# A feed-forward layer and its router in one program, with its products in half-precision parts

## The edit

The router's stage and the feed-forward layer become one block, written out without loops. The row norms, transposes and router products of the first six chunks (of 256 rows) come ahead of the first hidden product; those of the other seven are placed between the products of the first four chunks. The transposed rows, `w1`, `w2` and the Gelu values are each split into a high and a low f16 part, and each f32 product becomes three f16 products (high x high, high x low, low x high), summed in PSUM; scales from the norms of the weights keep the parts in range. The steps of the router's choice are replaced by others (`max` over rows of 64, counts by products with a step matrix) and are spread over chunks 4 to 7; the gated additions follow from chunk 8 on. The experts' weights are read once here for their norms (squares on ACT); the peaks, the splitting and the store of the parts are gone from this stage. `mean_aggregation` reads the f32 weights instead of stored parts and splits them there, the high part on ACT and the low part on DVE, an expert for every three tiles; its loops are written out, and three of its double buffers become single.

```diff
-W_PEAK = float(2 ** 14)
...
+        norm = RowNorm(nc, ctx, sem, "r0_ln", stats)
+        h = sb("r0_h", [P, 2, 2, D])
+        hT = [sb(f"r0_hT{u}", [P, KD, CH]) for u in range(4)]
+        HT = [sb(n, [P, KD, NP], F16) for n in ("HT_hi", "HT_lo")]
+        rw = sb("r0_w", [P, KD, E0])
+        w1, w2 = sb("w1", [P, KD, F0]), sb("w2", [P, MF, D])
+        w1p = [sb(n, [P, KD, F0], F16) for n in ("w1_hi", "w1_lo")]
+        w2p = [sb(n, [P, MF, D], F16) for n in ("w2_hi", "w2_lo")]
...
+        Gp = [[sb(f"G_{n}{u}", [P, MF, CH], F16) for n in ("hi", "lo")] for u in range(2)]
...
+        def fronts(c):
+            first = AHEAD + 2 * c
+            return range(min(first, NCH), min(first + 2, NCH))
...
-            def weights(e, u):
-
-                if not isinstance(e, int) or e < E1:
-                    wait(sp, parts_ready, e - 1)
-                    sp.dma_start(stage[u][:, :], dram["eW1"][:, ds(e, 1), :].rearrange("p e n -> p (e n)")
-                                 ).then_inc(stage_in[u], 16)
-                if not isinstance(e, int) or e > 0:
-                    sp.wait_ge(parts_ready, e)
-                    sp.dma_start(dram["w1_parts"][:, ds(e - 1, 1), :].rearrange("p e n -> p (e n)"),
-                                 parts[1 - u][:, :, :, :].rearrange("p k h n -> p (k h n)")
-                                 ).then_inc(parts_stored[1 - u], 16)
-
-            steps(sp, weights, 2, E1, E1 + 1)
...
-            def share_peak(e, u):
-
-                settled(pool, peak_waits, (peak_ready, e + 1))
-                pool.dma_start(dram["peaks"][ds(e, 1), :].rearrange("e p -> p e"), peak[u][:, :]).then_inc(peak_out, 16)
-
-                settled(pool, peak_waits, (peak_out, 16 * (e + 1)))
-                pool.dma_start(peaks[u][:, :], dram["peaks"][ds(e, 1), :].to_broadcast([P, P])).then_inc(peak_in[u], 16)
-
-            steps(pool, share_peak, 2, E1, E1)
...
-            def hidden_part(c, u, m):
-                b = m // 2
-
-                if m % 2 == 0:
-                    wait(pe, active, MF * c + m - 2)
+            def turn(q):
+                pe.wait_ge(h_done, 2 * q + 2)
+                wait(pe, hT_ready, q - 1)
+                wait(pe, lo_ready, q - 1)
                 for k in range(KD):
-                    mm = nc.tensor.matmul(psH[b % 2][:, (m % 2) * CH:(m % 2 + 1) * CH], w1[:, k, m * P:(m + 1) * P],
-                                          HT[:, k, ds(c * CH, CH)], start=(k == 0), stop=(k == KD - 1))
+                    for s in range(2):
+                        mm = nc.tensor.transpose(psT[q % 2][:, (2 * k + s) * P:(2 * k + s + 1) * P],
+                                                 h[:, q % 2, s, k * P:(k + 1) * P], ident[:, :])
+                mm.then_inc(turned, 1)
+
+            def route(q):
+                pe.wait_ge(hT_ready, q + 1)
+                wait(pe, L_taken, q - 1)
+                for s in range(2):
+                    for k in range(KD):
+                        mm = nc.tensor.matmul(psR[q % 2][:, s * E0:(s + 1) * E0], hT[q % 4][:, k, s * P:(s + 1) * P], rw[:, k, :],
+                                              start=(k == 0), stop=(k == KD - 1))
+                mm.then_inc(routed, 1)
+
+            def hidden_part(c, b):
+                wait(pe, active, 4 * c + b - 1)
+                for m in (2 * b, 2 * b + 1):
+                    terms = [(0, 0), (0, 1), (1, 0)]
+                    for n, (left, right) in enumerate(terms):
+                        for k in range(KD):
+                            mm = nc.tensor.matmul(psH[b % 2][:, (m % 2) * CH:(m % 2 + 1) * CH],
+                                                  w1p[left][:, k, m * P:(m + 1) * P],
+                                                  HT[right][:, k, c * CH:(c + 1) * CH], start=(n == 0 and k == 0),
+                                                  stop=(n == len(terms) - 1 and k == KD - 1))
                 mm.then_inc(hidden, 1)
 
-            def output_part(c, u, s):
-                pe.wait_ge(active, MF * (c + 1))
-                wait(pe, y_copied, 2 * c + s - 1)
-                for m in range(MF):
-                    mm = nc.tensor.matmul(psY[s][:, 0:D], G[u][:, m, s * P:(s + 1) * P], w2[:, m, :],
-                                          start=(m == 0), stop=(m == MF - 1))
-                mm.then_inc(y_done, 1)
-
-            def iteration(c, u):
-
-                if not isinstance(c, int) or c < NCH:
-                    for m in range(MF):
-                        hidden_part(c, u, m)
-                if not isinstance(c, int) or c > 0:
-                    for s in range(2):
-                        output_part(c - 1, 1 - u, s)
-
-            pe.wait_ge(w1_in, 32)
-            iteration(0, 0)
-            pe.wait_ge(w_in, 32)
-            iteration(1, 1)
-            for c in range(2, 6):
-                iteration(c, c % 2)
-
-            pe.wait_ge(r_in, 48)
-            pe.wait_ge(chosen_ready, 1)
-            for stationary in (tri, ones):
-                if stationary is ones:
-                    pe.wait_ge(before_ready, 1)
-                for c in range(RC):
-                    flat = chosen[:, :, :].rearrange("p t e -> p (t e)")
-                    mm = nc.tensor.matmul(psC[:, c, 0:W], stationary[:, :], flat[:, c * W:(c + 1) * W],
-                                          start=True, stop=True)
-                mm.then_inc(counted, 1)
-            with pe.Fori(6, NCH - 2, 2) as c:
-                for u in range(2):
-                    iteration(c + u, u)
-            for c in range(NCH - 1, NCH + 1):
-                iteration(c, c % 2)
+            def output_part(c, b):
+                s, half = b // 2, b % 2
+                pe.wait_ge(G_lo, 4 * c + 2 * half + 2)
+                if b == 0:
+                    wait(pe, y_taken, c - 1)
+                for m in range(4 * half, 4 * half + 4):
+                    for n, (left, right) in enumerate(((0, 0), (0, 1), (1, 0))):
+                        mm = nc.tensor.matmul(psY[c % 2][:, s * D:(s + 1) * D], Gp[c % 2][left][:, m, s * P:(s + 1) * P],
+                                              w2p[right][:, m, :], start=(m == 0 and n == 0),
+                                              stop=(m == MF - 1 and n == 2))
+                if b == 3:
+                    mm.then_inc(y_done, 1)
+
...
+            turn(0)
+            turn(1)
+            pe.wait_ge(r_in, 16)
+            route(0)
+            turn(2)
+            route(1)
+            pe.wait_ge(unit_set, 3)
+            pe.wait_ge(squared, 3)
+            nc.tensor.matmul(psY[0][:, 0:3], unit[:, :], squares[:, 0:3], start=True, stop=True).then_inc(summed, 1)
+            for q in range(3, AHEAD):
+                turn(q)
+                route(q - 1)
+            pe.wait_ge(w_lo, 1)
+            pe.wait_ge(c_in, 64)
+            for c in range(NCH + 1):
+                for b in range(4):
+                    if c < NCH:
+                        if b == 0:
+                            pe.wait_ge(lo_ready, c + 1)
+                        hidden_part(c, b)
+                    for q in fronts(c):
+                        if b == 1:
+                            turn(q)
+                        if b == 2:
+                            route(q - 1)
+                    if c == (NCH - AHEAD + 1) // 2 and b == 0:
+                        route(NCH - 1)
+                    if c > 0:
+                        if c == 1 and b == 0:
+                            pe.wait_ge(w_lo, 2)
+                        output_part(c - 1, b)
+                    if c == 6 and b == 1:
+                        column_counts()
+                    if c == 7:
+                        row_counts(b)
...
+            def front(q):
+                act.wait_ge(turned, q + 1)
+                wait(act, routed, q - 3)
+                nc.scalar.copy(hT[q % 4][:, :, :].rearrange("p k n -> p (k n)"), psT[q % 2][:, :]).then_inc(hT_ready, 1)
+                nc.scalar.activation(HT[0][:, :, q * CH:(q + 1) * CH], psT[q % 2][:, :].rearrange("p (k n) -> p k n", k=KD),
+                                     ACT.Copy, scale=H_SCALE).then_inc(hi_ready, 1)
+
+            def expert_load(e):
+                if e < 2:
+                    act.wait_ge(w_lo, e + 1)
+                else:
+                    act.wait_ge(e_squared, e - 1)
+                act.dma_start(held[e % 2][:, :, :].rearrange("p k n -> p (k n)"),
+                              dram["eW1"][:, e, :]).then_inc(e_in[e % 2], 16)
+
+            def expert_square(e):
+                act.wait_ge(e_in[e % 2], 16 * (e // 2) + 16)
+                flat = held[e % 2][:, :, :].rearrange("p k n -> p (k n)")
+                nc.scalar.activation(flat, flat, ACT.Square, accum_out=e_squares[:, e:e + 1]).then_inc(e_squared, 1)
+
+            def gelu(c, b):
+                act.wait_ge(hidden, 4 * c + b + 1)
+                if b == 0:
+                    wait(act, G_lo, 4 * (c - 1))
+                for m in (2 * b, 2 * b + 1):
```

(359 more changed lines are left out.)

191 lines of the change are left out of this document (81 added, 110 removed).

## The program it belongs to

```python
def _layernorm(x, axis=-1, eps=1e-05):
    m = jnp.mean(x, axis=axis, keepdims=True)
    v = jnp.var(x, axis=axis, keepdims=True)
    return (x - m) / jnp.sqrt(v + eps)
...
    def _L0_ffn_ref(hidden_states, router_w, w1, b1, w2, b2):
...
        logits = jnp.einsum('th,eh->te', x, router_w)
        probs_full = jax.nn.softmax(logits, axis=-1)
        probs, idx = jax.lax.top_k(probs_full, K)          # K = 2 of E = 64
...
        keep = pos < CAP                                    # CAP = 256 rows for one expert
...
        h = jax.nn.gelu(jnp.einsum('nh,fh->nf', buf, w1) + b1, approximate=False)
        y = jnp.einsum('nf,hf->nh', h, w2) + b2
        gate = jnp.where(keep, flat_p[order], 0.0)
        contrib = y[jnp.minimum(slot, E * CAP - 1)] * gate[:, None]
        out = jnp.zeros_like(x).at[tok].add(contrib)
...
    x = x + _L0_gnn_ref(_layernorm(x, axis=-1), adj, ...)
    x = x + _L0_ffn_ref(_layernorm(x, axis=-1)[None], ...)[0]
    x = x + _L1_gnn_ref(_layernorm(x, axis=-1), adj, ...)
    x = x + _L1_ffn_ref(_layernorm(x, axis=-1)[None], ...)[0]
    return x
```

## Where the time went without the edit

| what | value |
|---|---|
| time, median of 3 runs | 1331.69 us (1330.75 to 1333.65) |
| the profiled execution's own time | 1323.42 us |
| its span in the profile | 1321.8 us |
| PE busy | 1106.8 us (84%) |
| PE weight loads busy | 898.9 us (68%) |
| DVE busy | 861.4 us (65%) |
| ACT busy | 631.1 us (48%) |
| POOL busy | 122.9 us (9%) |
| mean granted TensorE clock | 0.92 of full speed |

### Its profile

The page is one execution under the profiler, slowest core; times in us unless marked ns, Lnnn a source line. Parts: engine busy times, 40 slices in busy tenths (PEclk is TensorE's granted clock), DMA queues, the critical chain, the costliest instruction groups (busy, mean ns, idle before and its releaser), DMA issues. The chain is left out here.

```text
span 1321.8 us, 24385 instructions
## 1 busy us (share of the span) xinstructions
PE 1106.8 (84%) x7322; PEld 898.9 (68%) x7323; DVE 861.4 (65%) x1887; ACT 631.1 (48%) x723; POOL 122.9 (9%) x135
## 2 busy tenths in 40 slices
PE   4759999999998979699748999996059999999940
PEld 3548888888897868588636888885026666666630
DVE  6479999999973562764674366667235556556526
ACT  2669999999953433133135444541023323323310
POOL 1000000000000000000000013222301211211210
PEclk9889999999997789899979999998579999999975
DMA  9937777777401303223234888771261111111117
GB/s 281 285 118 218 244 221 217 237 234 222 129 1 34 103 2 130 68 65 129 68 119 150 352 293 329 268 242 36 91 275 55 52 52 56 52 52 56 52 62 268
DMA packets 73189, 195.53 MB, mean 148 GB/s; under 512 B 8289, under 2 KB 58336, under 8 KB 62784
## 3 DMA queue, kind: packets, MB, share of 16 engines
q1 hardware_dynamic: 55776, 163.61, 37.0%
q0 software_dynamic: 9232, 18.52, 5.2%
q10 hardware_dynamic: 8144, 12.91, 2.7%
HBM read 141.28 MB, written 53.74 MB: 148 GB/s over the span
## 5 line engine op out<-in xcount | busy, mean ns | idle before, releaser
L586 PE MATMUL PS<-G,PT 128*128 128x256 f16 x2028 | 230.3, 273 | 0.0
L586 PEld LDWEIGHTS PS<-G,PT 128*128 128x128 f16 x2028 | 198.7, 98 | 22.9
L1196 PE MATMUL sum<-H,adjTh 128*128 128x257 f16 x676 | 153.6, 275 | 4.5 <-ACT adjTh L1162 4.5
L1198 PE MATMUL sum<-H,adjTh 128*128 128x256 f16 x676 | 153.7, 274 | 0.0
L1590 DVE SCALAR_TENSOR_TENSOR hb<-ePsH,w_unscale,eb 128x1024 f32<-128x1024 f32 x59 | 75.8, 1284 | 89.8 <-PE ePsH L1511 89.8
L1511 PE MATMUL ePsH<-W,xT_hi 128*128 x472 | 122.4, 382 | 4.8 <-DVE xT_lo L1581 4.8
L1531 PE MATMUL ePsY<-W,actT 128*128 x472 | 111.6, 380 | 0.2 <-issue 0.2
L573 PE MATMUL PS<-ident,probs 128*128 128x128 f32 x676 | 90.0, 280 | 22.2 <-DVE PT L434 20.5
L1547 ACT ACTIVATE xT_hi<-ePsX 128x256 f16<-128x256 f32 x59 | 22.6, 384 | 177.7 <-PE ePsX L1500 177.7
L887 PE MATMUL psH<-HT,w 128*128 128x256 f32 (+1 forms) x416 | 97.2, 391 | 11.5 <-ACT G L938 10.4
L434 DVE SCALAR_TENSOR_TENSOR PT<-PS,PT 128x1024 f16<-128x1024 f32 x104 | 103.6, 1018 | 4.4 <-ACT PT L283 4.4
(11 more groups left out here) (237 smaller groups left out, 1769.8 us busy)
## 6 DMA issues: line engine op xcount, KB each, us to landing
adjf<-adj_dram SPq DMA_DIRECT2D x26, 1664.0 KB, 8.0
adjTf<-adjT_dram SPq DMA_DIRECT2D x26, 1664.0 KB, 8.4
slot_rows<-blank SPq DMA_DIRECT2D x26, 1028.0 KB, 10.8
stage<-eW_dram SPq DMA_DIRECT2D x8, 1024.0 KB, 6.8
w_parts<-parts SPq DMA_DIRECT2D x8, 1024.0 KB, 4.6
W<-w_parts SPq DMA_DIRECT2D x8, 1024.0 KB, 10.5
xs<-slot_rows SPq DMA_DIRECT2D x59, 128.5 KB, 2.0
results<-results_dram ACTq DMA_DIRECT2D x12, 512.0 KB, 9.3
```

The lines of the kernel that those rows point to most:

```text
L586: mm = nc.tensor.matmul(acc[u][:, 0:D], left, right, start=(j == 0 and n == 0), stop=(j == T - 1 and n == 2))
L1196: nc.tensor.matmul(acc[u][:, 0:D + 1], left, H[:, j, 0:D + 1], start=(j == 0), stop=False, skip_group_check=True)
L1198: mm = nc.tensor.matmul(acc[u][:, 0:D], left, H[:, j, D + 2:2 * D + 2], start=False, stop=(j == T - 1), skip_group_check=True)
```

## Timing with the edit

The kernel now needs 5.4% less time.

The changed kernel takes 1259.12 us (median of 4 runs, 1257.41 to 1260.47) against 1332.54 us; the ratio is 0.9462, 95% interval 0.9446 to 0.9479. The two profiled spans differ by less, 1256.6 us against 1321.8 us: the profiled execution of the kernel before took 1323.42 us, 9 us under its median, and no profile shows where those 9 us lie.

What follows compares the result with a forecast made beforehand. PE's f32 products were taken to limit the chunks; the 267 us stage was to fall to about 193 us, 74 us less, with 4 us paid back in aggregation: 1262 us, between 1242 and 1284 us.

Steps and rivals of the forecast that it cites:

- start 26: Router's stage ahead of the chunks: shrinks from 40 us to about 26 us, estimated from its order of steps.
- products 133: Feed-forward chunks after the change: 96 f16 matmuls of 256 columns each, 10.2 us a chunk, 133 us for all 13.
- moved work 14: Some 14 us of transposes and router products move from the router's stage in between the chunks, so nothing is gained there.
- stalls 13: In the chunks: 13 us left for stalls from the router's choice on DVE and a lower clock at the start.
- tail 5 us: End of the feed-forward stage, where PE idles while DVE adds the last tiles: falls from 24 to about 5 us.
- those for before: Stretch from 410 to 677 us, 267 us: router's stage 40, f32 products 184, hole 13, tail 24 us.
- 184 us of f32 products: PE's limit in the chunks before: 7.07 us hidden part and 7.07 us output, 184 us over 13 chunks.
- 94 records of attention: Rate taken for the new products: attention's f16 matmuls run at 94 in 10 us at full clock.
- chunks 4 and 5 overfilled: The router's choice on DVE was to overfill these two chunks; stalls there fall under the 13 us left.
- the hole for the counts: In the chunks before: 13 us in which PE waits for the counts; it was to go.
- Splitting the experts' weights there: In aggregation, PE the limit: eight low parts of 2.35 us fit DVE's idle time but wait for ACT; 4 us cost.
- The strongest case against: In the chunks: ACT and DVE can't feed PE, clock 0.5, 20 us a chunk, about 1390 us; slower given 0.04.

## Afterwards

### Why the prediction was right, and which of its terms were off

**The main cause.** Both halves of the change take time off PE's path in the feed-forward stage, which fell from 262.4 to 188.6 us in the profiles; the whole kernel fell from 1332.54 to 1259.12 us. Run with f32 products and the rest of the change, the stage took 215.2 us. So making one ordered program of router and feed-forward, with other steps for the router's choice and with the experts' weights no longer split there, is worth 47.2 us, and the half-precision parts in it another 26.6 us. No run parts the 47.2 us among these three.

**Forecast and outcome.** The forecast was 1262 us, between 1242 and 1284 us, and the stage was to lose 74 us; it lost 73.8 us. That they match so closely is luck, as the sum is better than its terms. The terms named for the stage after (start 26, products 133, moved work 14, stalls 13, tail 5 us) add up to 191 us and not to 193 us, those for before to 261 of 267 us, and the errors below go both ways. The medians fell by 73.4 us, but the profiled spans by 65.2 us only; the 8 us between are seen in no profile.

**The products: the direction right, the size too large.** The forecast took 184 us of f32 products down to 133 us, 51 us less. A chunk's passes were read by their durations of 7.07 us, which overlap; their starts lie 6.91 us apart, so that 13 chunks are 2 x 13 x 6.91 = 179.7 us. The f16 rate was read by counting 94 records of attention in 10 us; 92 matmuls start in these 10 us, the others only reach into them, and 18 of the 94 belong to f32 operands with 128 columns. Starts lie 0.109 us apart, so that 13 x 96 of them are 136 us. The saving is 43.7 us. The Trainium skill, on the page TensorE: Matmul & The Clock Gate, in the section "Wait — 56ns, not 53.3ns?", puts the distance of warm matmuls at the columns over 2.4 GHz plus about 2.5 ns, which gives an estimate of 109.2 ns for 256 columns; the trace agrees.

An f32 matmul here is two records of 0.216 us, 0.432 us or 4 times an f16 one. With a fourth f16 product added, low x low, the chunks took 197.9 us, 1.8 us of them waits, and with f32 products 193.9 us. The page FP8 and Floating Point Precision of the Trainium skill, section "TensorE Precision Notes", says that true f32 is 4 passes, high and low parts crossed; these times agree with the four. By that the change leaves out one pass of four.

**What the parts cost.** The forecast left 13 us for stalls behind DVE and a lower clock, and saw chunks 4 and 5 overfilled. Measured were 9.1 us of waits for low parts and counts, 6.1 us of them in chunks 4 and 5 (from 494 to 514 us DVE was busy 19.75 of 20 us). The start was put at 26 us and took 22.1 us; with f32 products, which have nothing to split ahead, it took 17.1 us. So 43.7 us of PE leave 26.6 us: the start takes 5.0 us and the waits take 9.1 us. Of the remaining 3.0 us some 1.7 us are lost in the last chunk, where PE ran for 3.4 us at a granted clock of 0.50; the rest was not traced.

**The one program.** With f32 products and the rest of the change, the first hidden product comes 17.1 instead of 35.9 us after the stage begins (18.8 us), the tail shrinks from 18.8 to 4.1 us (14.7 us), and the chunks, though they now hold the transposes and router products of seven chunks, fall from 207.6 to 193.9 us (13.7 us). The forecast had the start, the tail and the hole for the counts, in which PE was idle for 9.9 of the 13 us. It missed a second hole, 7.6 us in which PE waited for Gelu because ACT waited for the exponentials' input, and it counted some 5 us of the next stage, its norm and its load of weights, into the tail. These errors and those of the products nearly cancel. It did not say why the tail was there: DVE had stood 83.6 us in 7 waits for the experts' peaks to come back from DRAM, and added the last 14 tiles after PE's end.

**The aggregation.** Splitting the experts' weights there was to cost 4 us; it cost 7.7 us. Of these, 6.9 us lie at six tiles, one for every expert from the third on, and 0.8 us in the first tile, which ran longer at a granted clock of 0.50. At three of the six PE waited for the router's choice (2.7 us in all), which stood on DVE behind a low part of 2.35 us; at the other three it waited for the halved adjacency (3.2 us), because ACT waited for a load of weights (9.5 us in 5 waits). With the loads issued a tile sooner and the low parts last in DVE's order, these six tiles took 7.32 or 7.82 us as before the change, but ACT's new wait for DVE made three others 12.4 to 14.3 us long, and the kernel took 1271.5 us. So it is the order of the splits around the one staging tile, and not the three buffers made single; an order without either wait was not tried.

**The strongest case against** was that ACT and DVE can't feed PE, so that its clock falls and the kernel takes 1390 us. It didn't happen: from 514 to 585 us ACT was busy 48 of 71 us and DVE 44, PE 70, with a granted clock of 1.00. DVE held PE up for 9.1 us in all, 6.1 of them in chunks 4 and 5, and after the start the clock fell in the last chunk alone, for 3.4 us.

### What to carry to other kernels

Before pricing faster products, add up what the stage loses around them: here idle starts, holes and tails were worth 47.2 us, and three f16 products in place of one f32 product 26.6 us of a nominal 43.7 us. Read the rate of an engine from distances between starts, since durations overlap and a count of records in a short window takes in some that began before it. A split placed on an engine that PE depends on in the same loop cost, here, by its place in that engine's order and not by its length alone.

### What the runs showed that was not expected

PE's clock fell after a short wait in one place and not after longer ones in another. The waits in the changed kernel's chunks 4, 5 and 12, and a stretch of busy time after the last:

```profile
496.95 0.28 PE L884 MATMUL c_psY<-c_w_hi,c_G_hi 128*128 128x256 f16 x1 [2.34 <-DVE c_G_lo L1053]
511.40 0.28 PE L884 MATMUL c_psY<-c_w_hi,c_G_hi 128*128 128x256 f16 x1 [3.80 <-DVE c_G_lo L1053]
587.61 0.28 PE L884 MATMUL c_psY<-c_w_hi,c_G_hi 128*128 128x256 f16 x1 [1.99 <-DVE c_G_lo L1053]
```

```profile
588.05:591.45 3.40, 3.40 (x18) 2.43 (x16) 3.15 (x9) 0.00 (x0) 0.00 (x0) 0.50 0.00 0
```

In the last chunk PE waited 1.99 us for a low part; shortly after, its matmuls came 0.21 us apart from 588.1 to 591.3 us and then 0.109 us again. In chunks 4 and 5 waits of 2.3 and 3.8 us left the granted clock at 1.00 (494 to 514 us). In the aggregation with the loads issued a tile sooner, a wait of 3.2 us was followed by 3.4 us at 0.50. So the length of one wait alone doesn't tell.

The first 3.4 us of the chunks also ran at half rate, after a start in which PE was busy 14.7 of 22 us at 0.53. The Trainium skill, page TensorE: Matmul & The Clock Gate, section "What's actually happening", says that the throttled state is the default and that activity releases it; the start agrees, as the clock rose to 1.00 while the f16 products ran without a gap. Busy time alone doesn't tell either: in the router's stage before the change PE was busy 36.97 of 40 us at a granted clock of 0.53.
